# 84 unread 512-column products on TensorE between the attention front and the first expert rows of an adaLN mixture-of-experts block

## The chip, the cores and the metric

The kernel runs on one core of a Trainium2 chip. The metric is the device time of one launch in microseconds (us), as the median of several launches. Engines are TensorE (PE in the profile), VectorE (DVE), ScalarE (ACT), GpSimd (POOL) and SyncE (SP), which here issues DMAs.

## The reference

One adaLN block over x of 16 batches x 512 tokens x 256 features, in float32: linear attention without softmax, then a router over 8 experts that chooses 2 for each token.

```python
h = _layernorm(x) * (1 + ca) + sa
# attention: q, k normalised; out = q * sum_t(k * v); then @ Wout + bout
x = x + ga * _L0_attn_ref(h, Wqkv, bqkv, Wout, bout)
h = _layernorm(x) * (1 + cb) + sb
scores = softmax(h @ router_w); expert_weights, top_experts = top_k(scores, 2)
for k in range(2):            # capacity 1024 tokens for each expert and choice
    y = _dispatch_compute(h, top_experts[:, k], w1, w2, capacity)   # gelu(xe @ w1) @ w2
    out = out + y * expert_weights[:, k][:, None]
x = x + gb * (out + bias)
```

## The kernel before

The program has two parts in one launch, and each of the five engines runs its own list of instructions, tied to the others by semaphores.

**The front** (`attend_and_route`) walks over the 16 batches m, each of 512 tokens as 4 tiles of 128 rows. Products are made of float32 values split into a high and a low part (`hi`, `lo`), so each product is three matmuls of float32r. Every engine runs a software pipeline written out by hand: `pipeline` calls, for each step n, a list of stages, and a stage with offset `off` works on batch n + off. TensorE's list in a step is: turn the normalised x (batch n+2), `kv_tiles` (n+1), `ranks` (n-1: 11 small bf16 matmuls that count the tokens of each expert), `q_lengths` (n: 16 matmuls of one column), `output` (n: 24 matmuls of 256 columns), `kv_sums` (n+1: 16 of one column), `x1_turn` (n: 8 transposes), `q_product` (n+1: 12 matmuls of 512 columns) and `route` (n: 16 matmuls of 8 columns). A step n = 15 has no batch 16 or 17, so only `ranks` of batch 14 and `q_lengths`, `output`, `x1_turn` and `route` of batch 15 are left in it. Step n = 16 has only `ranks` of batch 15.

VectorE does the rest of each batch: among its stages in a step are, in this order, the logits and choices of batch n-1, the rank arithmetic of n-1, `scaled` (n-1), `attended` (n: writes x1 at L921, and waits for `output`), the statistics of batch n, and then `shifted` (n-1: writes the rows h at L961). GpSimd waits for those rows and sends them with 8 indirect DMAs a batch (L381, `scatter`) to the places in `expert_in` that the ranks give, 4 for the first choice (k = 0) and 4 for the second. Between two batches it issues the DMA of L393 and writes labels (L407, L409).

**The back** (`experts`) walks over 32 blocks of 512 rows, m = 0 to 31, 4 blocks to an expert. For each block SyncE loads `xin` (L1146), TensorE turns it with 8 transposes (`turn_x`, L1262), ScalarE writes `xT_hi` (L1218), VectorE `xT_lo` (L1314). Then `hidden(m, q)` for q = 0 to 3 is 12 matmuls of 512 columns each (L1276 to L1278), and `result(m, j)` 24 matmuls of 256 columns each (L1290 to L1292). The next block's turn stands behind `hidden(m, 0)`. The first weights, already in SBUF, are split by ScalarE (L1223 for w1, L1228 for w2) and VectorE (L1319, L1324) when the front is over. The load of block 0 waits for the first four scatters of every batch, those of k = 0.

`front_over(engine)`, at the head of each engine's list in the back, waits for the last ranks, the last shares, the last rows h and the last store of x1.

Of the kernel before, what the change touches and what calls it, by code (L numbers as in the profile page):

```python
# [14 lines left out]
P = 128  # L15
B, T, D = 16, 512, 256
# [11 lines left out]
BLK = 512  # L28
# [89 lines left out]
def attend_and_route(nc, sb, ps, sem, x_rows, Wqkv, bqkv, Wout, bout, router_w, ffn_bias, cond, wmod,  # L118
# [12 lines left out]
    wqkv_hi = sb("wqkv_hi", [P, C, 3 * D], F32R)  # L131
# [29 lines left out]
    hT_hi = sb("hT_hi", [P, 2, C, T], F32R)  # L161
# [49 lines left out]
    ps_kv = ps("ps_kv", [P, 2, 2 * D])  # L211
# [41 lines left out]
    def step(stages, n, i, par):  # L253
        for stage, off in stages:
            m = n + off
            if isinstance(m, int) and not 0 <= m < B:
                continue
            stage(m, i + (par + off) // 2, (par + off) % 2)

    def pipeline(engine, stages, *setups):  # L260


        for n in range(-3, B + 2):
            for at, setup in setups:
                if n == at:
                    setup()
            step(stages, n, n // 2, n % 2)
# [270 lines left out]
    def tensor(pe):  # L538
# [26 lines left out]
        for c in range(C):  # L565
            last = pe.matmul(ps_qo[0:48, 1], shift48[:, c], wqkv_sb[:, c, D:3 * D],
                             start=(c == 0), stop=(c == C - 1))
# [140 lines left out]
        def ranks(m, i, par):  # L708
# [9 lines left out]
            for j in range(J - 1):  # L718
# [2 lines left out]
                                 start=False, stop=(j == J - 2))  # L721
            last.then_inc(s["rank_done"], 1)

        pipeline(pe, [(x_turned, 2), (kv_tiles, 1), (second_turned, 1), (router_columns, 1), (ranks, -1),
                      (router_sums_of, 0), (q_lengths, 0), (output, 0), (kv_sums, 1),
                      (x1_turn, 0), (q_product, 1), (route, 0)], (-1, row_products), (-1, setup_waits))

    def vector(dve):

# [349 lines left out]

    ends = Ends(first_w_in, s["rank_done"], s["shares_ready"], s["h2_ready"], x1_out, biased_out, scattered)  # L1080
    return Engines(sync, gpsimd, scalar, tensor, vector), ends


def experts(nc, sb, ps, sem, w1, w2, w1_raw, w2_raw, in_blocks, ident, gates_dram, out_flat, ends):
    DEEP = 4
    w1_hi = sb("w1_hi", [P, 2, C, F], F32R)
# [15 lines left out]
    ps_h = ps("ps_h", [P, 2, 2, BLK])  # L1102
# [5 lines left out]
    w1hi_ready, w1lo_ready, w2hi_ready, w2lo_ready = map(sem, "w1hi_ready w1lo_ready w2hi_ready w2lo_ready".split())  # L1108
# [8 lines left out]
    def after(engine, what, count):  # L1117
        if count > 0:
            engine.wait_ge(what, count)

    def visits(m):
        return m // 2 + 1

    def front_over(engine):
        engine.wait_ge(ends.ranked, B)
        engine.wait_ge(ends.shares_ready, B)
        engine.wait_ge(ends.h2_ready, B)
        engine.wait_ge(ends.x1_out, 16 * B)
# [126 lines left out]
    def tensor(pe):  # L1255
        def turn_x(m):
            pe.wait_ge(xin_in[m % 2], 16 * visits(m))
            after(pe, xhi_ready, m)
            after(pe, xlo_ready, m)
            for j in range(J):  # L1260
                for c in range(C):
                    last = pe.transpose(ps_x[:, c, j * P:(j + 1) * P], xin[:, m % 2, j, c * P:(c + 1) * P],  # L1262
                                        ident[:, :])
            last.then_inc(xT_done, 1)

        def hidden(m, q):
            w, par = m // PER % 2, m % 2
            if q == 0:
                pe.wait_ge(xhi_ready, m + 1)
                pe.wait_ge(xlo_ready, m + 1)  # L1270
            after(pe, g_ready, PAIRS * m + q - 1)
            for f in (2 * q, 2 * q + 1):
                to = ps_h[:, q % 2, f % 2]
                fs = slice(f * P, (f + 1) * P)
                for c in range(C):
                    pe.matmul(to, w1_hi[:, w, c, fs], xT_hi[:, par, c], start=(c == 0), stop=False)  # L1276
                    pe.matmul(to, w1_hi[:, w, c, fs], xT_lo[:, par, c], start=False, stop=False)  # L1277
                    last = pe.matmul(to, w1_lo[:, w, c, fs], xT_hi[:, par, c], start=False, stop=(c == C - 1))  # L1278
            last.then_inc(h_done, 1)

        def result(m, j):
            w, par = m // PER % 2, m % 2
            if j == 0:
                pe.wait_ge(ghi_ready, PAIRS * m + PAIRS)
                pe.wait_ge(glo_ready, PAIRS * m + PAIRS)
            after(pe, y_ready, J * m + j - 1)
            to = ps_y[:, j % 2, 0:D]
            rows = slice(j * P, (j + 1) * P)
            for f in range(FC):
                pe.matmul(to, g_hi[:, par, f, rows], w2_hi[:, w, f], start=(f == 0), stop=False)  # L1290
                pe.matmul(to, g_hi[:, par, f, rows], w2_lo[:, w, f], start=False, stop=False)  # L1291
                last = pe.matmul(to, g_lo[:, par, f, rows], w2_hi[:, w, f], start=False, stop=(f == FC - 1))  # L1292
            last.then_inc(y_done, 1)

        front_over(pe)
        turn_x(0)
        for m in range(M):
            if m % PER == 0:
                pe.wait_ge(w1lo_ready, m // PER + 1)
            if m % PER == 1:  # L1300
                pe.wait_ge(w2lo_ready, m // PER + 1)
            for q in range(PAIRS):
                hidden(m, q)
                if q == 0 and m + 1 < M:
                    turn_x(m + 1)
                if m > 0:
                    result(m - 1, q)
        for j in range(J):
            result(M - 1, j)

    def vector(dve):
# [60 lines left out]
        for j in range(J):  # L1372
            result(M - 1, j)
            add_so_far(M - 1, j)

    return Engines(sync, gpsimd, scalar, tensor, vector)


# [20 lines left out]
```

## Time and profile before

| | |
|---|---|
| median of 3 launches | 1169.64 us (1169.14 to 1172.21) |
| the profiled launch, its own time | 1170.49 us |
| its span, first to last instruction | 1168.7 us |
| mean granted TensorE clock | 0.97 |
| TensorE busy (matmuls) | 1101.6 us, 94% |
| VectorE, ScalarE, GpSimd busy | 53%, 48%, 53% |

Times inside the profile are us from the start of the span. The granted clock is a share of the full 2.4 GHz, so 1.00 is that level and 0.50 is 1.2 GHz; a stretch that holds both shows a value between them. A matmul's duration in a timeline includes its way through the array; the time it costs in a row of many is the distance of the starts. A number in square brackets at the end of a timeline row is the idle time of the engine before it, and what ended it.

### The profile page before, as it was taken

The page shows a single profiled execution, that of the slowest core. Times are in us where ns is not written, and L with a number is a line of the kernel's source. Part 1 is how long each engine was busy: PE and PEld are TensorE (multiplying, and loading weights), DVE is VectorE, ACT ScalarE, POOL GpSimd, SP SyncE. Part 2 cuts the span into 40 slices and gives each one's busy share as a digit, 9 for nine tenths or more (in the row PEclk, how much of TensorE's full clock was granted, in tenths as well). Part 3 has the DMA queues.
Part 4 walks back from the last instruction along what each step waited for, and adds up shares of the span by engine and source line. Part 5 has one row for each costly group of instructions (what it writes and reads, how often), then busy time and mean ns, then how long its engine had stood idle before and what let it go on. Part 6 is the DMA issues. An engine that isn't in the chain of part 4 may idle for free.

```text
span 1168.7 us, 19266 instructions
## 1 busy us (share of the span) xinstructions
PE 1101.6 (94%) x7158; PEld 982.5 (84%) x7158; DVE 614.9 (53%) x1519; ACT 558.0 (48%) x901; POOL 623.4 (53%) x661
## 2 busy tenths in 40 slices
PE   6897999999996299999999999999999999999995
PEld 4786888888886289999999999999999999999995
DVE  7476888888876245334434434434434543444332
ACT  4575767676753264345334434434444434443430
POOL 1023545354555732747557557575574664755744
PEclk9998999999996599999999999999999999999998
DMA  8995675766855623324323422432432432322311
GB/s 310 330 307 150 156 202 151 180 178 154 256 138 134 213 69 125 101 85 133 120 78 107 154 86 90 166 105 72 152 117 77 142 110 89 104 79 78 102 56 69
DMA packets 55581, 161.53 MB, mean 138 GB/s; under 512 B 11317, under 2 KB 19976, under 8 KB 53440
## 3 DMA queue, kind: packets, MB, share of 16 engines
q0 software_dynamic: 29184, 83.40, 26.1%
q1 hardware_dynamic: 26304, 76.91, 18.8%
q8 instruction: 57, 0.93, 0.3%
q14 instruction: 36, 0.29, 0.1%
HBM read 101.61 MB, written 67.83 MB: 145 GB/s over the span
## 4 chain that ended last, share of the span: by engine, by line
PE 86%; DVE 8%; DMA 2%; issue 2%; ACT 1%; POOL 0%; SPq 0%; DVEq 0%; POOLq 0%
PE ps_y L1290 10%; PE ps_y L1292 10%; PE ps_y L1291 10%; PE ps_h L1276 10%; PE ps_h L1278 10%; PE ps_h L1277 10%; PE ps_s L672 3%; PE ps_x L1262 2%; PE ps_s L704 2%; DVE x L921 2%; PE ps_kv L629 2%; DMA xt<-in_L_attn_x 2%; PE ps_kv L630 2%; PE ps_qo L685 2%; PE ps_kv L631 1%
## 5 line engine op out<-in xcount | busy, mean ns | idle before, releaser
L1332 DVE TENSOR_TENSOR g_lo<-g,g_hi 128x1024 fp32r<-128x1024 f32 x128 | 156.9, 1226 | 412.4 <-ACT g_hi L1237 412.4
L1233 ACT ACTIVATE g<-ps_h 128x1024 f32<-128x1024 f32 x128 | 131.5, 1027 | 415.0 <-PE ps_h L1278 415.0
L1290 PE MATMUL ps_y<-w_hi,g_hi 128*128 128x256 f32 x1024 | 291.6, 285 | 0.7 <-issue 0.7
L1292 PE MATMUL ps_y<-w_hi,g_lo 128*128 128x256 f32 x1024 | 288.5, 282 | 0.0
L1291 PE MATMUL ps_y<-w_lo,g_hi 128*128 128x256 f32 x1024 | 287.9, 281 | 0.0
L1187 POOL DMA_INDIRECT out_dram<-y,ids x128 | 136.6, 1067 | 208.7 <-DVE y L1350 174.8
L381 POOL DMA_INDIRECT expert_in<-h,row x128 | 135.5, 1059 | 170.0 <-DVE h L961 94.1
L1276 PE MATMUL ps_h<-xT_hi,w_hi 128*128 128x512 f32 x512 | 203.3, 397 | 2.5 <-DVE xT_lo L1314 2.5
L1278 PE MATMUL ps_h<-xT_hi,w_lo 128*128 128x512 f32 x512 | 202.9, 396 | 0.0
L1277 PE MATMUL ps_h<-xT_lo,w_hi 128*128 128x512 f32 x512 | 202.4, 395 | 0.0
L1290 PEld LDWEIGHTS ps_y<-w_hi,g_hi 128*128 128x128 f32 x1024 | 192.9, 188 | 4.9 <-issue 0.8
L1291 PEld LDWEIGHTS ps_y<-w_lo,g_hi 128*128 128x128 f32 x1024 | 193.1, 189 | 4.3
L1292 PEld LDWEIGHTS ps_y<-w_hi,g_lo 128*128 128x128 f32 x1024 | 192.6, 188 | 0.0
L1180 POOL DMA_INDIRECT so_far<-out_dram,ids x128 | 146.4, 1144 | 63.3 <-issue 36.7
L1172 POOL DMA_INDIRECT gb<-gates_dram,ids x128 | 154.6, 1208 | 38.5 <-issue 33.8
L1237 ACT ACTIVATE g_hi<-g 128x1024 fp32r<-128x1024 f32 x128 | 135.7, 1060 | 4.1
L1278 PEld LDWEIGHTS ps_h<-xT_hi,w_lo 128*128 128x128 f32 x512 | 96.9, 189 | 22.8
L1276 PEld LDWEIGHTS ps_h<-xT_hi,w_hi 128*128 128x128 f32 x512 | 96.9, 189 | 19.9 <-issue 2.8
L1277 PEld LDWEIGHTS ps_h<-xT_lo,w_hi 128*128 128x128 f32 x512 | 97.3, 190 | 17.2
L1343 DVE SCALAR_TENSOR_TENSOR y<-ps_y,share,gb 128x256 f32<-128x256 f32 x128 | 61.3, 479 | 16.0 <-PE ps_y L1292 16.0
L629 PE MATMUL ps_kv<-wqkv_hi,hT_hi 128*128 128x512 f32 x128 | 56.0, 437 | 13.7 <-DVE kv L875 13.5
L1262 PE MATMUL ps_x<-ident,xin 128*128 128x128 f32 x256 | 34.0, 277 | 20.8 <-DMA xin<-expert_in 20.8
(174 smaller groups left out, 1684.7 us busy)
## 6 DMA issues: line engine op xcount, KB each, us to landing
expert_in<-zeros SPq DMA_DIRECT2D x16, 1040.0 KB, 15.6
xin<-expert_in SPq DMA_DIRECT2D x32, 520.0 KB, 3.7
w_raw<-in_L_ffn_w SPq DMA_DIRECT2D x16, 1024.0 KB, 6.3
xt<-in_L_attn_x SPq DMA_DIRECT2D x16, 512.0 KB, 6.2
xt<-gates_dram POOLq DMA_DIRECT2D x16, 512.0 KB, 9.6
out_dram<-x SPq DMA_DIRECT2D x16, 512.0 KB, 5.2
out_dram<-gates_dram POOLq DMA_DIRECT2D x16, 512.0 KB, 7.5
gates<-gates_dram SPq DMA_DIRECT2D x16, 384.0 KB, 6.5
```

The lines of the kernel that those rows point to most:

```text
L381: pool.indirect_dma_start(out=expert_in, out_offset=bass.IndirectOffsetOnAxis(ap=at, axis=0), in_=h2[:, par, j], in_offset=None, bounds_ch ...
L1172: pool.indirect_dma_start(out=gb[:, m % 2, j], out_offset=None, in_=gates_dram, in_offset=index(m, j, SEL)).then_inc(gb_in[m % 2], 16)
L1180: pool.indirect_dma_start(out=so_far[:, m % 2, j], out_offset=None, in_=out_flat, in_offset=index(m, j, TOK), bounds_check=B * T - 1, oob_ ...
L1187: pool.indirect_dma_start(out=out_flat, out_offset=index(m, j, TOK), in_=y[:, m % 2, j], in_offset=None, bounds_check=B * T - 1, oob_is_er ...
L1237: act.activation(g_hi[:, m % 2, 2 * q:2 * q + 2], g[:, q % 2], ACT.Copy).then_inc(ghi_ready, 1)
L1276: pe.matmul(to, w1_hi[:, w, c, fs], xT_hi[:, par, c], start=(c == 0), stop=False)
L1277: pe.matmul(to, w1_hi[:, w, c, fs], xT_lo[:, par, c], start=False, stop=False)
L1278: last = pe.matmul(to, w1_lo[:, w, c, fs], xT_hi[:, par, c], start=False, stop=(c == C - 1))
L1290: pe.matmul(to, g_hi[:, par, f, rows], w2_hi[:, w, f], start=(f == 0), stop=False)
L1291: pe.matmul(to, g_hi[:, par, f, rows], w2_lo[:, w, f], start=False, stop=False)
L1292: last = pe.matmul(to, g_lo[:, par, f, rows], w2_hi[:, w, f], start=False, stop=(f == FC - 1))
L1332: dve.tensor_tensor(g_lo[:, m % 2, 2 * q:2 * q + 2], g[:, q % 2], g_hi[:, m % 2, 2 * q:2 * q + 2].bitcast(F32), ALU.subtract).then_inc(glo ...
```

## The change

`hold(k)` is a stage that does something only for batch 15: it issues k matmuls of 512 columns on fixed float32r operands (`hT_hi`, `wqkv_hi`) into the bank `ps_kv[:, 0]`, each one starting the sum afresh, and nobody reads them. It waits for no semaphore and increments none. Four such stages are put in TensorE's list: 9 products ahead of `ranks` of batch 14, 7 ahead of `x1_turn`, 4 ahead of `route` (all in step 15) and 8 ahead of `ranks` of batch 15 (step 16). At the head of the back, behind `front_over`, TensorE waits for the first split of w1 (`w1hi_ready`) and issues 56 matmuls of 512 columns on `w1_hi` into `ps_h`, ahead of `turn_x(0)`.

```diff
+        def hold(products):
+            def same_product(m, i, par):
+                if m == B - 1:
+                    for _ in range(products):
+                        pe.matmul(ps_kv[:, 0], hT_hi[:, 1, 0, 0:P], wqkv_hi[:, 0, D:3 * D], start=True, stop=True)
+            return same_product
+
-        pipeline(pe, [(x_turned, 2), (kv_tiles, 1), (second_turned, 1), (router_columns, 1), (ranks, -1),
+        pipeline(pe, [(x_turned, 2), (kv_tiles, 1), (second_turned, 1), (router_columns, 1), (hold(9), 0), (hold(8), -1), (ranks, -1),
                       (router_sums_of, 0), (q_lengths, 0), (output, 0), (kv_sums, 1),
-                      (x1_turn, 0), (q_product, 1), (route, 0)], (-1, row_products), (-1, setup_waits))
+                      (hold(7), 0), (x1_turn, 0), (q_product, 1), (hold(4), 0), (route, 0)], (-1, row_products), (-1, setup_waits))
...
         front_over(pe)
+        pe.wait_ge(w1hi_ready, 1)
+        for _ in range(56):
+            pe.matmul(ps_h[:, 0, 0], w1_hi[:, 0, 0, 0:P], w1_hi[:, 0, 0, 0:BLK], start=True, stop=True)
         turn_x(0)
```

## Rows read from the trace of the kernel before

**Rows 1.** The page: span, granted clock in 40 slices, chain by engine.
```profile
span 1168.7 us, 19266 instructions
...
PEclk9998999999996599999999999999999999999998
...
PE 86%; DVE 8%; DMA 2%; issue 2%; ACT 1%; POOL 0%; SPq 0%; DVEq 0%; POOLq 0%
```

**Rows 2.** Windows: bounds us, length, busy by engine (instructions), PEclk, DMA share, GB/s.
```profile
344.00:356.00 12.00, 11.86 (x101) 11.22 (x100) 9.30 (x33) 4.68 (x15) 5.27 (x7) 1.00 0.78 149
357.00:360.00 3.00, 1.25 (x15) 1.26 (x16) 2.86 (x19) 2.94 (x7) 2.39 (x3) 0.58 0.27 96
368.00:372.00 4.00, 1.11 (x9) 0.88 (x9) 3.87 (x13) 1.09 (x2) 0.00 (x0) 0.89 0.95 232
372.00:408.00 36.00, 10.58 (x46) 9.12 (x47) 12.89 (x37) 8.64 (x11) 27.62 (x28) 0.50 0.55 179
...
32.00:36.00 4.00, 2.29 (x22) 2.19 (x21) 2.50 (x8) 3.00 (x6) 0.00 (x0) 1.00 1.04 245
36.00:40.00 4.00, 4.00 (x15) 3.27 (x15) 1.04 (x3) 0.00 (x0) 0.00 (x0) 0.58 1.06 304
40.00:44.00 4.00, 4.00 (x23) 3.36 (x22) 0.00 (x0) 2.84 (x6) 0.00 (x0) 1.00 1.01 416
```

**Rows 3.** Timeline of TensorE, step 14: start us, duration us.
```profile
344.03 0.26 PE L714 MATMUL ps_m<-onehot,ones_b 128*128 128x16 bf16 x4
...
351.01 1.09 PE L696 MATMUL ps_T<-ident,x 128*128 128x128 f32 x8
...
354.74 1.84 PE L704 MATMUL ps_s<-router_cb,wmod_sb 128*128 128x8 f32 x16
```

**Rows 4.** Timeline of TensorE, step 15.
```profile
358.75 0.28 PE L714 MATMUL ps_m<-onehot,ones_b 128*128 128x16 bf16 x4 [2.16 <-DVE onehot L1009]
...
369.78 1.09 PE L696 MATMUL ps_T<-ident,x 128*128 128x128 f32 x8 [1.82 <-DVE x L921]
371.98 3.59 PE L704 MATMUL ps_s<-router_cb,wmod_sb 128*128 128x8 f32 x16 [1.11 <-ACT wmod_sb L518]
```

**Rows 5.** Timeline of VectorE: x1 in steps 14 and 15, split of w1.
```profile
349.30 1.66 DVE L921 SCALAR_TENSOR_TENSOR x<-ps_qo,rq,xt 128x256 f32<-128x256 f32 x4 [1.18 <-PE ps_qo L687]
...
368.06 1.66 DVE L921 SCALAR_TENSOR_TENSOR x<-ps_qo,rq,xt 128x256 f32<-128x256 f32 x4 [4.39 <-PE ps_qo L687]
...
385.35 2.29 DVE L1319 TENSOR_TENSOR w_lo<-w_raw,w_hi 128x2048 fp32r<-128x2048 f32 x1 [2.58 <-ACT w_hi L1223]
```

**Rows 6.** Timeline of GpSimd: first scatter of batch 14, first two of batch 15.
```profile
373.52 1.07 POOL L381 DMA_INDIRECT expert_in<-h,row  x1 [6.53 <-issue]
...
385.61 2.97 POOL L381 DMA_INDIRECT expert_in<-h,row  x1 [0.78 <-POOL h L409]
388.89 1.84 POOL L381 DMA_INDIRECT expert_in<-h,row  x1 [0.31 <-issue]
```

**Rows 7.** The chain that ended last, from the fourth scatter of batch 15.
```profile
392.31 2.36 DMA expert_in<-h,row
...
394.74 4.23 DMA xin<-expert_in
```

**Rows 8.** Timeline of ScalarE: the split of w1.
```profile
382.95 1.91 ACT L1223 ACTIVATE w_hi<-w_raw 128x2048 fp32r<-128x2048 f32 x1 [6.03 <-DVE h L961]
```

**Rows 9.** Timeline of TensorE, the first blocks of the back.
```profile
399.11 1.94 PE L1262 MATMUL ps_x<-ident,xin 128*128 128x128 f32 x8 [20.80 <-DMA xin<-expert_in]
403.51 0.77 PE L1276 MATMUL ps_h<-xT_hi,w_hi 128*128 128x512 f32 x1 [2.46 <-DVE xT_lo L1314]
...
408.73 1.03 PE L1262 MATMUL ps_x<-ident,xin 128*128 128x128 f32 x8
...
409.83 0.39 PE L1277 MATMUL ps_h<-xT_lo,w_hi 128*128 128x512 f32 x1
...
420.57 0.40 PE L1278 MATMUL ps_h<-xT_hi,w_lo 128*128 128x512 f32 x1
```

## The prediction

> **What bounds the kernel now.** I read the page first: TensorE holds 86% of the chain that ended last, and its granted clock is full in nearly every slice but two, the 13th and 14th of 40, with 6 and 5 tenths [rows 1]. These are the end of the front and the beginning of the back (a slice is 29.2 us, so they reach from 351 to 409 us). Then I asked for windows around them. Step 14 still runs wholly at 2.4 GHz, and the stretch from 372 to 408 us wholly at 1.2 GHz [rows 2]. In between the clock fell, rose and fell again: in 357 to 360 us the mean is 0.58, that is full clock for 16% of 3 us, so it fell near 357.5, in the wait of 2.16 us for the last choices but one [rows 2, 4]; in 368 to 372 us the mean 0.89 is full clock for 3.1 us and then a fall near 371.1 [rows 2]. Last I read the timelines of TensorE, VectorE and GpSimd there, and the chain. The reader should see three things: the last batch has no next batch to fill TensorE's waits; TensorE's slow clock lengthens work that GpSimd's scatters wait for; and then TensorE idles 20.80 us for the rows of block 0 and begins the back cold [rows 9]. From 409 us on nothing but TensorE's own work is on the chain, so whatever `hidden(0, 0)` ends earlier, the end comes earlier.
>
> **The change part by part.** Nothing is removed. 84 products are added, 28 in the front and 56 ahead of `turn_x(0)`.
>
> *What a product costs.* At 2.4 GHz the 512-column matmuls of this size, each with a weight load of its own, start 0.2335 us apart (46 distances between 409.83 and 420.57) [rows 9]. At 1.2 GHz the 12 of `hidden(0, 0)` take 408.73 - 403.51 = 5.22 us, 0.435 each [rows 9]. A stretch c of slow clock therefore loses 0.463 c.
>
> *Do the front's products lie in waits?* The 9 take 2.10 us, where the wait is 2.16 [rows 4]. The 7 take 1.63, in a wait of 1.82 before the transposes, and the 4 take 0.93 in one of 1.11 before `route` [rows 4]. The 8 take 1.87; the wait for the last choices is of the kind of the 2.16 one. All fit, with 0.06 to 0.3 us left over, so I cost them at nothing; a product that runs over delays the stage behind it by at most its own 0.23 (that is the upper bound of each of the four), or all 28 together by 0.194 x 28 = 5.4 us more if the clock stayed low.
>
> *What they give.* Ahead of each light stretch now stands a dense one, as in a usual step, where the row shows the full clock through the same `ranks` and `q_lengths` [rows 2, 3]. With the clock held, the way from the first `ranks` matmul to x1 on VectorE is that of step 14, 349.30 - 344.03 = 5.27 us, in place of 368.06 - 358.75 = 9.31: 4.04 us [rows 3 to 5]. `route` takes 1.84 in place of 3.59: 1.75 more [rows 3, 4]. The transposes show 1.09 in both steps and give nothing.
>
> *What of it reaches the rows.* The rows h of batch 14 are written by VectorE behind x1 of batch 15, so the first scatter of batch 14, at 373.52, comes 4.04 earlier [rows 6]. From there GpSimd is in one chain up to the fourth scatter of batch 15 at 392.31 [rows 6, 7]; `route`'s 1.75 does not shorten it, since h of batch 15 is done at 382.95, before it is wanted at 385.61 [rows 6, 8]. What the 1.75 does is to start the split of the weights 5.8 us earlier instead of 4.04. Before, VectorE's splits begin at 385.35 and the two scatters next to them take 2.97 and 1.84 where the first of batch 14 took 1.07, which is 2.7 us lost [rows 5, 6]. Now the splits meet the DMA of L393 and the labels for some 1.8 us, and the scatters for less. Bounds: nothing gained if those wait instead, 1.8 gained if they do not; and 0.6 lost if the writing of h now falls on a scatter of batch 14. I take a gain of 0.5. The Trainium skill (DMA: Bandwidth & Descriptors, on how GpSimd builds descriptors) says that VectorE in some modes locks GpSimd out of the SBUF state that every GpSimd-issued DMA writes; the scatter of 2.97 us agrees [rows 6], and by that rule L393's DMA would wait as well and the 0.5 would be nearer to 0.
>
> So the fourth scatter and with it `xin` come 4.5 us earlier (2.36 and 4.23 us of DMA follow as before [rows 7]), and `turn_x(0)` could start at 399.11 - 4.54 = 394.6.
>
> *Do the 56 products end by then?* They start when ScalarE has split w1: 382.95 + 1.91 - 5.8 = 379.1 [rows 8]. TensorE has idled some 6.5 us then, so they begin at 1.2 GHz. Before, dense work from 403.51 was at 1.2 GHz up to about 408.6 (0.50 in all of 372 to 408) [rows 2, 9], 5.1 us; the shortest slow spell that I found, in the setup, is 0.58 over 4 us between full windows, 3.4 us [rows 2]. So they take 56 x 0.2335 = 13.1 plus 1.6 to 2.4, and end at 393.7 to 394.5. They fit, barely; each us by which they run over would be lost in full.
>
> *What they give.* `turn_x(0)` at full clock as in 351.01: 1.09 for 1.94, 0.85 [rows 3, 9]. Then TensorE waits 2.46 for `xT_lo` as before, and `hidden(0, 0)` takes 12 x 0.2335 = 2.80 in place of 5.22 if the clock is still full: 2.42 [rows 9].
>
> *Is it still full?* Between the end of the products (394.1) and `hidden(0, 0)` (394.6 + 1.09 + 2.46 = 398.2) lie 4 us with nothing but 8 transposes. The nearest row is the stretch from x1 to `route` before: from 368.0 to 371.98, also 4 us, also 8 transposes of 1.09 us, and there the clock fell 0.9 us before the end [rows 2, 4]. I follow it: the clock falls about 0.9 us before `hidden(0, 0)`, and the shortest spell of 3.4 leaves 2.5 us of it on the products, which lose 0.463 x 2.5 = 1.2. Bounds: 0 and the whole 2.42. The Trainium skill (TensorE: Matmul & The Clock Gate, PE-mode transpose) says that transposes do not count as TensorE being busy in the way that matmuls do. The fall near 371.1, right behind 1.09 us of them, agrees [rows 2, 4].
>
> *Sum.* 4.04 + 0.5 + 0.85 + 2.42 - 1.2 = 6.6 us, from 1170.49 to 1163.9, a span of 1162.1. The median of the launches shown is 0.85 below the profiled one, so I say 1163.0.
>
> **The rivals.**
>
> *A. The clock is held through the turn too.* For it: the gap may come out shorter if the 56 products end late. Then the 1.2 is not lost: 7.8 us, 1161.8.
>
> *B. The clock falls in the front all the same*, in the 2.3 us of `ranks` and `q_lengths` behind the 9 products. For it: they are light, and the gap of 2.16 brought the fall before. Against it: step 14 has the same stretch at 1.00 [rows 2, 3]. Then most of the 4.04 and the 0.5 are gone, some 1 us stays, and the back gives its 2.1: 3.1 us, 1166.5.
>
> *C. The products outlast the wait.* They start later than I think, or stay slow longer, and `turn_x(0)` stands behind them. With 1 to 2 us of overrun, less the 1.2 since the gap is short: 1163 to 1164. This one ends on the other side when it goes far: at 0.435 each all 56 last 24.4 us, from 379.1 to 403.5, 4.4 us behind the old 399.11; the gap then begins at a clock as low as before, and the time is 1174.0. It decides beyond 402.4 (399.11 and the 3.3 that the warm start gives back at most), that is 23.3 us for the 56. Against it: dense work of this kind brought the clock up after 5.1 us.
>
> *D. The front's gain does not reach the rows*, because GpSimd's chain is bound by something that did not move. Against it: GpSimd idled 6.53 us before 373.52 [rows 6]. Then only 2.1 stays: 1167.5.
>
> **How the numbers follow.** Forecast 0.44, A 0.26, B 0.11, C 0.11 (0.03 of it slower), D 0.05; 0.03 is left for what I do not see. Most cases lie between 1161.8 and 1166.5. I widen by 1.3 below (the collision's full 1.8 instead of 0.5) and to just above B: 1160.5 to 1166.8. A difference of 0.3%, 3.5 us, is about what a measurement of this kernel tells from none, so faster means below 1166.1: forecast, A, most of C and some of B, 0.87; same 0.09; slower 0.04.
>
> **What the profile after would show.** The granted clock at 1.00 from 344 to about 372 us; x1 of batch 15 near 364.0; `route` of 1.84 us; the first scatter of batch 14 near 369.5; the first of the 56 products near 379.1, with starts 0.43 apart and after 3 to 5 us 0.23; the last at about 394; the turn at 394.6; `hidden(0, 0)` from 398.2, its first products at 0.43 if the clock fell and all at 0.23 in A; and from there on the old timeline moved as a whole. The prediction is wrong if the clock falls in the front, if the turn waits for the products and not for `xin`, or if the back does not stay bound by TensorE.

## The result, and the profile after

The changed kernel took 1167.34 us (median of 10 launches, 1164.57 to 1170.14) beside 1170.13 us for the kernel before (10 launches, 1169.0 to 1173.16). The ratio is 0.9967, with a 95% interval of 0.9953 to 0.9981: 3.9 us faster (2.2 to 5.5), where 6.6 us were forecast; the two medians themselves lie 2.8 us apart. A second set of 8 launches, among the experiments, gave 1164.71 us and 0.9951 (0.9928 to 0.9974). Both kernels differ by 4 to 6 us from launch to launch, which turned out to be part of the matter.

The page of the profile after, span and granted clock; the slices at 6 and 5 tenths in [rows 1] are now at 9 and 7:

```profile
span 1168.2 us, 19434 instructions
...
PEclk9898999999999799999999999999999999999998
```

The profiled launch took 1169.97 us, hardly less than the 1170.49 of the one before. The timeline of VectorE says why. Columns are start and duration in us:

```profile
352.32 1.66 DVE L928 SCALAR_TENSOR_TENSOR x<-ps_qo,rq,xt 128x256 f32<-128x256 f32 x4 [1.18 <-PE ps_qo L687]
...
368.59 1.66 DVE L928 SCALAR_TENSOR_TENSOR x<-ps_qo,rq,xt 128x256 f32<-128x256 f32 x4 [1.90 <-PE ps_qo L687]
...
384.13 2.29 DVE L1329 TENSOR_TENSOR w_lo<-w_raw,w_hi 128x2048 fp32r<-128x2048 f32 x1 [2.58 <-ACT w_hi L1230]
```

x1 of batch 14 starts at 352.32 here and at 349.30 in [rows 5]. That is 3.0 us lost ahead of the first added instruction, so it is not of the change. The windows show part of it in the setup: from 24 to 48 us the mean granted clock is 0.79 here and 0.86 in the launch before, at the same instructions. From here on I therefore count from x1 of batch 14 to the end of the span: 1168.7 - 349.3 = 819.4 us before and 1168.2 - 352.3 = 815.9 after, 3.5 us less, which agrees with the ratio.

TensorE in step 15, to set beside [rows 4]:

```profile
361.76 0.26 PE L714 MATMUL ps_m<-onehot,ones_b 128*128 128x16 bf16 x4
...
370.30 1.09 PE L696 MATMUL ps_T<-ident,x 128*128 128x128 f32 x8 [0.19 <-DVE x L928]
...
372.51 1.95 PE L704 MATMUL ps_s<-router_cb,wmod_sb 128*128 128x8 f32 x16 [0.20 <-ACT wmod_sb L518]
374.32 2.12 PE L728 MATMUL ps_kv<-wqkv_hi,hT_hi 128*128 128x512 f32 x8
```

The waits are filled in this launch: 2.16, 1.82 and 1.11 us of idle time have become about 0.2 or nothing, the 8 products ahead of the last `ranks` take 2.12 us, and `route` takes 1.95 us for 3.59. But from the first `ranks` matmul (361.76) to x1 of batch 15 (368.59) are 6.83 us, where 5.27 was forecast and 9.31 was before. The windows, with the granted clock in the third column from the end, tell what is missing:

```profile
352.00:362.00 10.00, 9.86 (x72) 8.53 (x72) 8.14 (x37) 5.46 (x11) 3.27 (x4) 1.00 0.85 179
364.00:368.00 4.00, 4.00 (x22) 4.00 (x23) 2.48 (x10) 0.38 (x2) 3.08 (x4) 0.57 0.20 73
380.00:384.00 4.00, 0.21 (x1) 0.24 (x2) 1.51 (x2) 2.26 (x2) 3.09 (x3) 0.63 0.20 69
384.00:388.00 4.00, 4.00 (x10) 3.17 (x11) 3.87 (x2) 1.45 (x1) 3.21 (x5) 0.51 0.57 106
400.00:404.00 4.00, 1.53 (x8) 1.13 (x6) 1.23 (x1) 2.31 (x2) 3.12 (x6) 0.69 1.02 406
404.00:408.00 4.00, 4.00 (x11) 3.09 (x10) 0.00 (x0) 0.00 (x0) 3.08 (x4) 0.50 1.07 380
408.00:412.00 4.00, 4.00 (x22) 3.29 (x21) 1.23 (x1) 2.09 (x2) 3.35 (x5) 0.95 0.60 197
```

Up to 364.0 the clock is full, 9 products and all. In 364 to 368 it is 0.57: it fell just as `output` began, stayed low for 3.4 us and was full again for the rest. In 380 to 388 the first of the 56 products run at 1.2 GHz, as expected. In 400 to 404 the 0.69 says that it fell near 401.5, and with 0.50 and 0.95 in the next two it was low to about 408.4.

GpSimd, beside [rows 6], and the chain behind it, beside [rows 7]:

```profile
374.05 1.07 POOL L381 DMA_INDIRECT expert_in<-h,row  x1 [4.04 <-issue]
...
379.32 1.82 POOL L381 DMA_INDIRECT expert_in<-h,row  x1 [0.30 <-DVE h L1032]
...
384.98 0.96 POOL L393 DMA_DIRECT2D out_dram<-gates_dram  x1
...
386.93 2.64 POOL L381 DMA_INDIRECT expert_in<-h,row  x1 [0.79 <-POOL h L409]
389.87 1.01 POOL L381 DMA_INDIRECT expert_in<-h,row  x1 [0.31 <-issue]
```

```profile
392.46 2.37 DMA expert_in<-h,row
...
394.90 4.40 DMA xin<-expert_in
```

The first scatter of batch 14 to the fourth of batch 15 is 392.46 - 374.05 = 18.41 us, against 392.31 - 373.52 = 18.79. One of the scatters of batch 14 now takes 1.82 us, at the place where VectorE writes h2c of batch 15; the first of batch 15 takes 2.64 under the second split, and the next 1.01. L393, issued in the middle of the first split (384.13 to 386.42), took its usual 0.96 us.

The beginning of the back, beside [rows 9]:

```profile
383.79 14.90 PE L1305 MATMUL ps_h<-w_hi 128*128 128x512 f32 x56 [6.71 <-ACT w_hi L1230]
399.35 1.09 PE L1269 MATMUL ps_x<-ident,xin 128*128 128x128 f32 x8 [0.66 <-DMA xin<-expert_in]
402.91 0.76 PE L1283 MATMUL ps_h<-xT_hi,w_hi 128*128 128x512 f32 x1 [2.46 <-DVE xT_lo L1324]
...
408.16 1.15 PE L1269 MATMUL ps_x<-ident,xin 128*128 128x128 f32 x8
```

The 56 products take 14.9 us and the turn waits 0.66 us for its rows, so they fit. The turn takes 1.09 us. `hidden(0, 0)` takes 408.16 - 402.91 = 5.25 us: it was at 1.2 GHz from end to end, as before.

### The profile page after: what moved, and what is told of

It reads as the page before. It is cut to its first block, busy times and chain, and to the rows that moved or that the text cites. A ratio compares the mean times of both kernels' runs of the same rounds, so it can differ in the third digit from the quotient of the medians.

```text
span 1168.2 us, 19434 instructions
## 1 busy us (share of the span) xinstructions
PE 1121.2 (96%) x7242; PEld 996.5 (85%) x7242; DVE 615.0 (53%) x1519; ACT 558.1 (48%) x901; POOL 623.4 (53%) x661
## 4 chain that ended last, share of the span: by engine, by line
PE 86%; DVE 8%; DMA 2%; issue 2%; ACT 1%; POOL 1%; SPq 0%; DVEq 0%; POOLq 0%
PE ps_y L1297 11%; PE ps_y L1299 10%; PE ps_y L1298 10%; PE ps_h L1283 10%; PE ps_h L1285 10%; PE ps_h L1284 10%; PE ps_s L672 2%; PE ps_x L1269 2%; DVE x L928 2%; PE ps_s L704 2%; PE ps_kv L629 2%; DMA xt<-in_L_attn_x 2%; PE ps_kv L630 2%; PE ps_kv L631 1%; PE ps_qo L685 1%
## 5 line engine op out<-in xcount | busy, mean ns | idle before, releaser
L630 PE MATMUL ps_kv<-wqkv_lo,hT_hi 128*128 128x512 f32 x128 | 51.8, 404 | 0.0
```

## The experiments

Twelve runs were made, one of them the changed kernel once more. Two numbers leave out what a launch's setup costs: the distance from x1 of batch 14 to x1 of batch 15, which holds the front's last step, and from x1 of batch 14 to the end of the span. They are of one launch each, and still differ from launch to launch by 1 us and more: e2 runs the front of the kernel before, unchanged, and has 17.74 where that has 18.76. All distances in the table are from the one profiled launch of each kernel, in us; ratios are of all launches to those of the kernel before beside them.

| kernel | ratio (95%) | x1 to x1 | x1 to turn | hidden(0, 0) | x1 of 14 to end |
|---|---|---|---|---|---|
| before | | 18.76 | 31.05 | 5.22 | 819.4 |
| changed | 0.9967 (0.9953 to 0.9981) | 16.27 | 30.76 | 5.25 | 815.9 |
| a2, changed again | 0.9951 (0.9928 to 0.9974) | 16.16 | 30.76 | 4.36 | 814.7 |
| e1, front only | 0.9972 (0.9959 to 0.9985) | 16.26 | 30.92 | 4.96 | 816.5 |
| e2, back only | 0.9972 (0.9957 to 0.9987) | 17.74 | 32.72 | 4.30 | 818.2 |
| e3, 10 behind the turn | 0.9947 (0.9932 to 0.9961) | 16.27 | 30.95 | 2.88 | 813.6 |
| e4, and 3 behind ranks | 0.9944 (0.9924 to 0.9965) | 15.30 | 30.76 | 2.87 | 812.4 |
| e5, 72 for 56 | 0.9982 (0.9964 to 1.0000) | 16.28 | 34.33 | 2.87 | 816.9 |
| e6, without 8 and 4 | 0.9962 (0.9946 to 0.9978) | 16.27 | 30.76 | 5.25 | 816.0 |
| e8, e3 and splits wait | 0.9938 (0.9915 to 0.9961) | 16.27 | 30.45 | 2.87 | 813.1 |
| e9, e4 and splits wait | 0.9947 (0.9926 to 0.9967) | 16.95 | 30.04 | 2.87 | 813.3 |
| e10, e3 with 12 for 9 | 0.9933 (0.9909 to 0.9958) | 15.27 | 30.73 | 2.86 | 812.3 |
| e11, e9 and last bias behind | 0.9932 (0.9905 to 0.9958) | 15.42 | 29.38 | 2.87 | 811.1 |
| e12, e11 with 12 for 9 and 3 | 0.9903 (0.9885 to 0.9921) | 15.28 | 29.42 | 2.87 | 811.1 |

**The two halves.** e1 leaves out the back's products, e2 the front's.

```diff
 # e1
-        pe.wait_ge(w1hi_ready, 1)
-        for _ in range(56):
-            pe.matmul(ps_h[:, 0, 0], w1_hi[:, 0, 0, 0:P], w1_hi[:, 0, 0, 0:BLK], start=True, stop=True)
 # e2
-        ... (hold(9), 0), (hold(8), -1), (ranks, -1), ... (hold(7), 0), ... (hold(4), 0), ...
+        ... (ranks, -1), ...
```

> The change with the 56 products of the back left out, the 28 of the front kept. My theory (the front's products give the scatters of the last rows an earlier start, the 56 only warm the turn and hidden(0, 0)): the rows xin come as early as with the whole change, the turn takes 1.95 us and hidden(0, 0) 5.2 us as in the kernel before. The front's gain is 1.6 to 4.5 us by launch, since in the one profile of the changed kernel the clock fell once more in q_lengths: time 2 to 4 us below the kernel before, ratio 0.9965 to 0.998. Rival (the front's part is worth nothing, the gain of the whole change is the back's): ratio 1.000, and x1 of batch 15 no nearer to the first ranks matmul of its step than 9.3 us.

> The change with the four holds of the front left out, the 56 products of the back kept. My theory: they start near 384.9 where w1 is split, end 14.6 to 15.5 us later, near 400, up to 1 us behind the old arrival of the rows (399.1), so the turn is late by up to 1 us but takes 1.09 in place of 1.94 us, and hidden(0, 0) is slow again if the clock falls in the 4 us that hold only the transposes: 0 to 1 us gained, ratio 0.999 to 1.001. If the clock holds through the turn: 2 to 2.5 us gained, ratio 0.998. Rival (the back's part carries the gain of the change): ratio 0.9967 and the front as before.

TensorE in e1, then in e2, at the beginning of the back:

```profile
394.47 1.94 PE L1269 MATMUL ps_x<-ident,xin 128*128 128x128 f32 x8 [22.42 <-DMA xin<-expert_in]
398.87 0.76 PE L1283 MATMUL ps_h<-xT_hi,w_hi 128*128 128x512 f32 x1 [2.46 <-DVE xT_lo L1321]
...
403.83 1.03 PE L1269 MATMUL ps_x<-ident,xin 128*128 128x128 f32 x8
```

```profile
388.06 15.04 PE L1305 MATMUL ps_h<-w_hi 128*128 128x512 f32 x56 [6.76 <-ACT w_hi L1230]
402.94 1.03 PE L1269 MATMUL ps_x<-ident,xin 128*128 128x128 f32 x8
406.43 0.77 PE L1283 MATMUL ps_h<-xT_hi,w_hi 128*128 128x512 f32 x1 [2.46 <-DVE xT_lo L1324]
...
410.73 1.04 PE L1269 MATMUL ps_x<-ident,xin 128*128 128x128 f32 x8
```

Of e1, x1 to x1 is the changed kernel's (16.26), the turn comes 30.92 us behind x1 as soon as the rows are there, and its 1.94 us and the 4.96 of `hidden(0, 0)` are nearly those of before. It gains 2.9 us to the end. That was expected, and the rival (nothing in the front) falls. In e2 the turn stands directly behind the 56 and waits for them: it comes 32.72 us behind x1 in place of 31.05. The turn at 1.03 and `hidden(0, 0)` at 4.30 give back 1.8. By its profile e2 gains 1.2 us, of which 1.0 lies in x1 to x1, where no instruction differs from the kernel before: the clock came up earlier within `output`. So the back's part alone is worth about 0.2 us there. Its ratio, 0.9972, is that of e1, more than the 0.998 at best that was expected, and says 1.5 to 5 us. I can't reconcile the two: the medians of launches carry the setup's differences, and 12 launches that reach from 1163.23 to 1172.69 leave it open. What the front and the back are worth apart is therefore read from one profile each, and the launches do not bear out the split.

**The clock behind the turn.** e3 fills the wait for `xT_lo` with 10 more products.

```diff
         turn_x(0)
+        for _ in range(10):
+            pe.matmul(ps_h[:, 0, 0], w1_hi[:, 0, 0, 0:P], w1_hi[:, 0, 0, 0:BLK], start=True, stop=True)
         for m in range(M):
```

> The whole change and 10 more unread 512-column products between turn_x(0) and the wait for xT_lo, where TensorE idles 2.46 us. My theory (the clock falls because that gap holds only transposes, and hidden(0, 0) pays up to 2.4 us): the 10 take 2.33 us and fit in the wait; the granted clock stays 1.00 from the products to the end; hidden(0, 0) takes 2.8 us in place of 5.25; 1 to 2.4 us less than the changed kernel, ratio to the kernel before 0.9950 to 0.9960. Rival (the fall is set off by something other than TensorE's lack of products in the gap): hidden(0, 0) stays at 5.2 us and the ratio at 0.9967.

TensorE, and the windows over it:

```profile
396.20 1.09 PE L1269 MATMUL ps_x<-ident,xin 128*128 128x128 f32 x8
397.05 2.54 PE L1308 MATMUL ps_h<-w_hi 128*128 128x512 f32 x10
399.76 0.47 PE L1283 MATMUL ps_h<-xT_hi,w_hi 128*128 128x512 f32 x1 [0.17 <-DVE xT_lo L1326]
...
402.64 0.60 PE L1269 MATMUL ps_x<-ident,xin 128*128 128x128 f32 x4
```

```profile
396.00:400.00 4.00, 3.75 (x20) 2.90 (x20) 1.23 (x1) 2.31 (x2) 3.12 (x6) 1.00 1.02 401
400.00:404.00 4.00, 4.00 (x23) 3.32 (x23) 0.00 (x0) 1.13 (x2) 3.08 (x4) 1.00 1.08 380
```

The ten start behind the transposes and leave 0.17 us of waiting in place of 2.46, the clock stays at 1.00, and `hidden(0, 0)` takes 402.64 - 399.76 = 2.88 us. The theory holds, and the same 2.86 to 2.88 came in all six later kernels with these ten products. It was the cheapest thing that the change had left out. With the products ahead of the turn and without these ten, `hidden(0, 0)` took 5.25, 4.36, 4.30, 5.25 and once, in e5, 2.87 us.

**How many in the back.** e5 has 72 for 56.

> The change with 72 products in the back in place of 56. Theory: 16 x 0.2335 = 3.7 us more of TensorE against 0.6 us of idle time before the rows land, so the turn is 3.1 us late and each microsecond of overrun is lost in full; the gap behind is as before and hidden(0, 0) may be partly faster as the clock has less time to fall (it was lost 5.25 us before): 0.7 to 3.1 us slower than the changed kernel, ratio 0.998 to 1.0. Rival (the overrun is hidden, since the first block's later stages wait for GpSimd or for DMAs): ratio as the changed kernel, 0.9967.

```profile
381.56 18.16 PE L1305 MATMUL ps_h<-w_hi 128*128 128x512 f32 x72 [6.69 <-ACT w_hi L1230]
399.57 1.03 PE L1269 MATMUL ps_x<-ident,xin 128*128 128x128 f32 x8
403.07 0.47 PE L1283 MATMUL ps_h<-xT_hi,w_hi 128*128 128x512 f32 x1 [2.46 <-DVE xT_lo L1324]
...
405.94 1.04 PE L1269 MATMUL ps_x<-ident,xin 128*128 128x128 f32 x8
```

The turn is 34.33 us behind x1, 3.57 us later than in the changed kernel. The 72 take 18.16 us for 14.90, and they also start 1.1 us later behind x1 (16.32 us for 15.20), for a reason that is told below; 0.66 us was idle before. So the overrun is paid in full. `hidden(0, 0)` was at full speed in this launch, which gave 2.4 back. The profile is 1.0 us worse than the changed one and the ratio 0.9982; this is the prediction's rival C, and the rival of this run (a hidden overrun) falls.

**Which of the front's four count.** e6 leaves out the 8 and the 4.

```diff
-        ... (hold(9), 0), (hold(8), -1), (ranks, -1), ...
+        ... (hold(9), 0), (ranks, -1), ...
-                      (hold(7), 0), (x1_turn, 0), (q_product, 1), (hold(4), 0), (route, 0)] ...
+                      (hold(7), 0), (x1_turn, 0), (q_product, 1), (route, 0)] ...
```

> The change without the 4 products ahead of route and the 8 ahead of the last ranks; 9, 7 and 56 stay. My theory (what route gains does not shorten the scatters, which are bound by the scatters of batch 14 before them): the clock falls behind the transposes and route takes about 3.6 us, the split of w1 starts up to 1.9 us later, and xin comes within 0.5 us of where it comes with the whole change, counted from the first scatter of batch 14 (18.4 us to the fourth of batch 15). The 56 then start 1.9 us later and end 1.2 us behind the rows, so the time is 0.5 to 1.5 us above the changed kernel: ratio 0.9975 to 0.998. Rival (route is on the way to the rows): xin 1.8 us later, ratio 0.9985.

```profile
367.66 1.95 PE L704 MATMUL ps_s<-router_cb,wmod_sb 128*128 128x8 f32 x16 [1.11 <-ACT wmod_sb L518]
...
394.50 1.10 PE L1269 MATMUL ps_x<-ident,xin 128*128 128x128 f32 x8 [0.57 <-DMA xin<-expert_in]
```

My expectation missed: the clock did not fall ahead of `route`, which took 1.95 us without the 4 products, so this run cannot tell whether a slow `route` would delay the rows. What it shows is that the two holds are worth nothing here: the turn is 30.76 us behind x1, the end 816.0 against 815.9, and the ratio of 0.9962 is that of the changed kernel within the intervals.

**The changed kernel once more.**

> The changed kernel itself once more, beside the others of this call, for a second profile of it and ten more launches. From x1 of batch 14 to the end of the span the kernel before has 1168.7 - 349.3 = 819.4 us, and the first profile of the changed one some 816. I expect 815 to 817 here again, hidden(0, 0) at 5.2 us or partly slow, and a ratio of 0.996 to 0.998. If the clock at the end of the front depends on the launch, this profile may show output of batch 15 at full speed, and then 814 to 815.

Its x1 to x1 is again 16.2 us and its `ranks` to x1 6.72: the clock fell in `output` here too. `hidden(0, 0)` took 4.36 us. So the two profiles of the same kernel differ by 1.2 us in what follows x1 of batch 14, most of it in `hidden(0, 0)` (0.9). The end at 814.7 and the ratio of 0.9951 are both better than was expected of a launch whose `output` is slow.

The turn waited for the products and not for the rows: `xin` was issued at 391.49 and landed 4.7 us later, at 396.2, and the turn began at 396.81. The 56 started 15.70 us behind x1, where it was 15.20 in the first profile, because the 8 products ahead of the last `ranks` took 2.85 us. They were slow in most kernels. Here are the 8 in e3, and then in e12, where they were not:

```profile
370.99 3.45 PE L728 MATMUL ps_kv<-wqkv_hi,hT_hi 128*128 128x512 f32 x8
```

```profile
370.61 2.10 PE L736 MATMUL ps_kv<-wqkv_hi,hT_hi 128*128 128x512 f32 x8
```

In seven of the eleven profiles that hold the 8 products (a2, e3, e4, e5, e9, e10, e11) they took 2.8 to 3.6 us and `ranks` came 0.3 to 1.0 us late; in the other four they took 2.1, which is what was reckoned. In e3 the granted clock is 1.00 from 368 to 371 us, 0.50 from 372 to 374 and 1.00 again from 375, so it fell about as they began. That does not delay the scatters, but it delays the split of the weights and with it the 56. The clock fell here in four of the five profiles whose `output` of batch 15 ran at full speed (e3, e4, e10 and e11, not e12).

**The clock in the front.** With 9 products ahead of `ranks`, and none behind, it fell in `output` in six of seven profiles (`ranks` to x1 6.7 to 6.8 us). In the seventh, e3, it held there (5.19) but had fallen in step 14, behind x1 of batch 14 and ahead of every added product. The transposes of that step take 1.84 us there, where they take 1.09 in [rows 3]:

```profile
350.70 1.84 PE L696 MATMUL ps_T<-ident,x 128*128 128x128 f32 x8
```

That the x1 to x1 of e3 is the same 16.27 us is chance: its slow spell lies in work that the change did not touch. e4 adds 3 products behind `ranks`, e10 instead 3 more ahead of it.

```diff
 # e4, on e3
-        ... (hold(9), 0), (hold(8), -1), (ranks, -1),
+        ... (hold(9), 0), (hold(8), -1), (ranks, -1), (hold(3), 0),
 # e10, on e3
-        ... (hold(9), 0), ...
+        ... (hold(12), 0), ...
```

> The whole change, the 10 products behind turn_x(0), and 3 more between ranks of batch 14 and q_lengths of batch 15. My theory (output of batch 15 falls to the low clock in three of four profiles because 2.3 us of ranks and q_lengths stand between the 9 products and it): the three cost 0.7 us on the way to output, and output runs at full speed, which gives back 1.6 us where the clock fell: from the first ranks matmul to x1 5.9 us in place of 6.8 (or of 5.2 where it held). By the median 0 to 0.9 us less than with the 10 alone, and a smaller spread; ratio 0.994 to 0.995. Rival (the fall comes from the phase of something outside TensorE's work): 6.8 + 0.7 = 7.5 us stay in most profiles, and the median is 0.7 us higher than with the 10 alone.

> The whole change with the 10 products behind turn_x(0), and 12 products in place of 9 ahead of ranks of batch 14, none behind it. Theory (what lets the clock fall is the length of the light stretch ranks and q_lengths, and not how few products stand ahead of it): ranks is 0.6 to 0.7 us later, and the clock falls in output all the same: 6.8 us from ranks to x1, so from x1 of batch 14 to that of batch 15 16.9 us (16.3 with 9 products, 15.3 with 3 behind ranks). Rival (the number of products is what counts, their place is not): 5.2 us from ranks to x1, 15.3 us from x1 to x1.

x1 of batches 14 and 15 in e10:

```profile
347.23 1.66 DVE L928 SCALAR_TENSOR_TENSOR x<-ps_qo,rq,xt 128x256 f32<-128x256 f32 x4 [1.18 <-PE ps_qo L687]
...
362.50 1.66 DVE L928 SCALAR_TENSOR_TENSOR x<-ps_qo,rq,xt 128x256 f32<-128x256 f32 x4 [0.90 <-PE ps_qo L687]
```

e4 gave the 15.3 us that were expected. My theory behind it, that the length of the light stretch decides and no more products ahead of it would help, fell with e10: 12 ahead gave 15.27 us, with 5.27 from `ranks` to x1, the very number of step 14. e9 then showed that 3 behind `ranks` do not always hold the clock. By the launches, e4 (0.9944) and e10 (0.9933) can't be told from e3 (0.9947), and the rival that was named ahead of e4, a fall that comes from something outside TensorE's work, is not excluded by one profile of each kernel.

**The splits and the scatters.** e8 holds VectorE's splits back; e9 does the same with the 3 behind `ranks`.

```diff
 # e8, on e3 (e9: on e4, with 53)
         front_over(dve)
+        rows_landed(dve, 0)
         w1_rest(0)
...
-        for _ in range(56):
+        for _ in range(46):
```

> The whole change with the 10 products behind turn_x(0), and VectorE's splits of w1 and w2 wait until the scatters of the first choice have landed; the products ahead of the turn are 46 in place of 56. Theory (VectorE's two splits hold up the first scatters of batch 15 by 1.7 to 2.8 us, and these are on the way to the rows): the four scatters that block 0 needs take 0.98 us each, the fourth is issued 15.0 us after the second scatter of batch 14 in place of 16.7 and more, xin lands 1.7 to 2.6 us earlier, the splits (4.5 us) still end before xT_lo, and the end comes 1.7 to 2.6 us earlier than with the 10 alone: ratio 0.9925 to 0.9935. Rival (the long scatters are due to DMA traffic, not to VectorE): the first two scatters of batch 15 stay at 2.6 and 1.8 us, and the time is that of the 10 alone, 0.9947.

> The 10 products behind turn_x(0), the 3 between ranks and q_lengths, VectorE's splits behind the landing of the first choice's scatters, and 53 products ahead of the turn. Seven profiles with 9 products and nothing behind ranks show output of batch 15 at the low clock in six, the one with 3 more behind ranks not. Theory: it is held here too, from the first ranks matmul to x1 5.9 us and not 6.8 or 7.5; from x1 of batch 15 to the turn 30.5 us as with the splits waiting before; from x1 of batch 14 to the end of the span 812.2 us; ratio 0.9930 to 0.9940. Rival (the one held profile was luck): 7.5 us to x1, 813.8 us to the end.

GpSimd in e8, the first two scatters of batch 15 and one for the second choice, and the chain from the fourth:

```profile
382.22 1.07 POOL L381 DMA_INDIRECT expert_in<-h,row  x1 [0.79 <-POOL h L409]
383.60 1.01 POOL L381 DMA_INDIRECT expert_in<-h,row  x1 [0.31 <-issue]
...
390.02 2.25 POOL L381 DMA_INDIRECT expert_in<-h,row  x1 [0.30 <-issue]
```

```profile
386.19 2.37 DMA expert_in<-h,row
...
388.63 5.64 DMA xin<-expert_in
```

The two take 1.07 and 1.01 us in place of 2.97 and 1.84 [rows 6], and the lengthening has moved to the scatter at 390.02, beside the splits that now start at 389.13. So the splits cause it, as the prediction said. From the first scatter of batch 14 to the fourth of batch 15 are 16.9 us, 1.5 less than in the first profile of the changed kernel and 0.7 less than in the second (17.55). But the load of `xin` took 5.64 us where it took 4.23 before and 4.40 after, so only 0.3 us of it reached the turn (30.45 for 30.76), and the end came 0.5 us earlier than in e3 (813.1 for 813.6) where 1.7 to 2.6 were expected. Why the load is longer is open. e9 has the same shorter chain and a load of 5.2. In the front it has 16.95 us from x1 to x1, and 7.51 from `ranks` to x1: the clock fell in spite of the three products. That is what the rival said.

**L393 behind the scatters.** e11 takes e9, with 50 products, and moves the last batch's L393 behind its scatters. e12 is the same with 12 products ahead of `ranks` and none behind.

```diff
 # e11, on e9 (e12: with (hold(12), 0) and without (hold(3), 0))
-        pipeline(pool, [(bias_added, -1), (x_gated, 1), (labelled, -1), (scatter, -1)])
+        def bias_before_last(m, i, par):
+            if m < B - 1:
+                bias_added(m, i, par)
+        def last_bias(m, i, par):
+            if m == B - 1:
+                bias_added(m, i, par)
+        pipeline(pool, [(bias_before_last, -1), (x_gated, 1), (labelled, -1), (scatter, -1), (last_bias, -1)])
...
-        for _ in range(53):
+        for _ in range(50):
```

> As the kernel with the 3 behind ranks and the splits waiting, but GpSimd issues L393 of batch 15 behind the scatters of that batch and not ahead of them, and 50 products stand ahead of the turn. Theory: the chain of scatters is shorter by L393's 0.96 us less what its labels took beside it (0.5), so xin is issued 0.5 to 1 us earlier; and since L393's 512 KB no longer run up to 10 us ahead of it, the load of xin tells what lengthened it from 4.2 to 5.6 us as it came earlier: if those bytes did, it is back at 4.2 to 4.5 us (xin 1.5 to 2 us earlier in all, 811 us from x1 of batch 14 to the end); if not, it stays at 5.6 or more and nothing or up to 1 us is gained.

> As the kernel with L393 of batch 15 behind its scatters (splits waiting, 10 behind the turn, 50 ahead of it), but with 12 products ahead of ranks of batch 14 and none between ranks and q_lengths. Theory formed from the profiles so far (how much dense work stands within a few microseconds ahead of the light stretch decides, and 12 products are enough where 9 were not in six of seven): output of batch 15 at full speed, 15.3 us from x1 to x1, 811 us from x1 of batch 14 to the end of the span, ratio 0.9925 to 0.9940. Rival (the held profile with 12 was luck, as one of seven with 9): 16.9 us from x1 to x1 and 812.6 us to the end.

x1 of batches 14 and 15 in e12:

```profile
349.60 1.66 DVE L936 SCALAR_TENSOR_TENSOR x<-ps_qo,rq,xt 128x256 f32<-128x256 f32 x4 [1.18 <-PE ps_qo L695]
...
364.88 1.66 DVE L936 SCALAR_TENSOR_TENSOR x<-ps_qo,rq,xt 128x256 f32<-128x256 f32 x4 [0.91 <-PE ps_qo L695]
```

In e11 the turn is 29.38 us behind x1, 0.7 less than in e9, and `xin` is issued 23.4 us behind x1 in place of 24.5. The load took 5.0 us against e9's 5.2 and e8's 5.6: taking L393's bytes away did not bring back 4.2. In e12 the clock held with 12 products once more, 15.28 us from x1 to x1, and the end is 811.1 us behind x1 of batch 14. The launches ran at 1161.26 us, a ratio of 0.9903 (0.9885 to 0.9921): clear of the kernel before, and of the changed one by the intervals. That is below the range that was expected (0.9925 to 0.9940), and it is of five launches; the profiles of e11 and e12 have the same 811.1 us, so they do not show why its launches are faster than those of e11 (0.9932).

## Why the prediction was right in its sign and too large in its size

The ratio of 0.9967 puts the start of 1169.64 us at 1165.8, inside the stated 1160.5 to 1166.8 and just below the 1166.1 from which the prediction speaks of faster; the bare median of 1167.34, beside a kernel before that ran at 1170.13, is above both. The forecast itself did not come. The prediction said that it is wrong if the clock falls in the front, and it fell there. What happened is rival B, and that the total of 3.5 us in the first profile is so near to B's 3.1 is partly luck: the front gave 2.8 where B left it 1, and the back 0.8 where B had 2.1.

*What bounds the kernel.* Confirmed. Between x1 of batch 14 and the end the gain found in the last step and in the first block is the gain of the whole (2.49 + 0.29 + 0.84 - 0.03 = 3.6 of 3.5 us): the back runs as before, moved as a whole.

*A product's cost and the waits.* The 9, the 7 and the 4 fit as said (about 0.2 us of idle time was left, or none), 56 products took 14.6 to 15.3 us in seven profiles where 14.7 to 15.5 was said, and an overrun of the products in the back is lost in full (e5). The 8 were put at nothing, and in seven of eleven profiles they overran by up to 1.0 us at a low clock; in the second profile of the changed kernel this made the 56 outlast the rows. The upper bound for all 28 at the low clock was worked out wrong: 0.435 - 0.2335 is 0.2015 us, and 28 of it 5.6 us in place of 5.4. Nothing rests on it.

*4.04 us to x1 of batch 15.* This term failed. It came to 2.49 and 2.60 us in two profiles, because the clock fell behind the 9 products in spite of them. The prediction argued that step 14 has the same `ranks` and `q_lengths` at 1.00. The light stretch is the same, but what stands ahead of it is not: in step 14 the dense `kv_tiles`, in step 15 `route` with its 16 matmuls of 8 columns and then 2.1 us of products. e10 and e12 give the term whole with 12 products (x1 to x1 15.3 us, 3.5 less than before; the 0.55 missing is what the three more products delay `ranks`). That the work ahead decides is my reading of these two profiles; e3, where the clock held behind 9, and e9, where it fell with 9 and 3, show that the launch has a part in it. This was rival B with the wrong price: I made it cost 3.5 us where a slow spell of 3.4 us cost 1.55 (6.83 for 5.27 us).

*0.5 us on the scatters.* Near in the first profile: 0.38 by the chain of scatters, 0.3 at the turn. Within it, the loss where VectorE writes h2c on a scatter of batch 14 is 0.84, above the 0.6 that I had as its bound, and the two scatters beside the splits gained 1.16. In the second profile the chain was 1.24 us shorter, inside the bound of 1.8, but the products then held the turn. The Trainium skill (DMA: Bandwidth & Descriptors, on how GpSimd builds descriptors) has GpSimd kept from writing descriptors while VectorE runs some modes. The scatters agree, 2.97 us under the splits [rows 6] and 1.07 without them in e8. L393, which GpSimd issues too, does not: it took 0.96 us in the middle of a split, and the measurement decides.

*0.85 us in the turn.* Right, 1.94 to 1.09.

*`hidden(0, 0)`.* The mechanism was right, the clock falls in the gap that holds only transposes (in four of five profiles, not in e5); e3 shows it by filling the gap. No run tells the part of the transposes in it from that of the idle time beside them. The size was not. I took the shortest spell that the trace has, 3.4 us, and gave 1.2 of 2.42 back. In the profile the low clock lasted from 401.5 to 408.4, twice as long, and nothing was gained (5.25 us); in a second profile 0.9 was. So the term was 0 to 0.9 in the changed kernel, where 1.2 was forecast. The row beside it, [rows 2, 9], had the warning: dense work from 403.51 had needed 5.1 us to bring the clock back.

*Sum.* For the changed kernel's first profile 2.49 + 0.29 + 0.84 - 0.03 = 3.6, for the second 2.60 + 0.29 + 0.90 + 0.86 = 4.65, against 6.6: the two terms of the clock are short by 1.4 to 1.6 and by 0.4 to 1.2. Rival D did not come. Rival C came in part in the second profile, where the turn began 0.6 us after its rows had landed; the prediction had named this too as a sign of being wrong.

## What to carry to other kernels

Work that nobody reads is worth its place only where TensorE waits anyway, and every light stretch must be covered: the change left the one behind the turn open, and with 10 products there `hidden(0, 0)` took 2.4 and 1.5 us less than in the two profiles without them. Products that just fill a wait at the full clock overrun it when the clock has fallen, as the 8 ahead of the last `ranks` did, and e6 lost nothing without them. A pattern that holds the clock in a usual step doesn't vouch for the last step, where its neighbour is missing: compare what stands ahead of the light stretch too. Price a fall of the clock by the spells that the trace shows at the same kind of place, the long ones too, and compare profiles from a common event behind the setup, not from the span's start.

## What the runs showed of the hardware that I had not expected

- Slow spells in the same dense work were not of one length. At `hidden(0, 0)` the clock was low from 401.5 to 408.4 us in the first profile of the changed kernel, 6.9 us, and for 3.4 us in the second. In `output` of batch 15 it was low for 3.4 us in each of the six profiles.
- The setup takes another way in each launch. In the first 104 us the slow spells lie at other places (the mean granted clock from 24 to 48 us is 0.72 in e9, 0.79 in the changed kernel and 0.86 in e3), and x1 of batch 14, up to which all the kernels have the same instructions, starts anywhere from 347.2 to 352.5 us. That is as wide as the spread of the launches, and larger than the change.
- The load of `xin`, always 520 KB, took from 4.2 to 5.7 us. It was longest, 5.0 to 5.7, in the kernels where the splits wait, and moving L393's 512 KB did not shorten it much. Its cause is open.
- In the kernel before, a scatter that GpSimd issued while VectorE split the weights took 2.97 us, and in e8, with the splits moved behind it, 1.07 us; the plain DMA of L393 took 0.96 us in the middle of a split.
